# A two-layer language-model tower on one core: one more token block carried over into the last scan stage

**Trace summary.** The page is one execution under the profiler, slowest core; times in us unless marked ns, Lnnn a source line. Parts: engine busy times, 40 slices in busy tenths (PEclk is TensorE's granted clock), DMA queues, the critical chain, the costliest instruction groups (busy, mean ns, idle before and its releaser), DMA issues.

```text
span 3381.4 us, 32670 instructions
## 1 busy us (share of the span) xinstructions
PE 3001.3 (89%) x9564; PEld 1764.1 (52%) x9564; DVE 2485.6 (74%) x2615; ACT 1624.2 (48%) x2939; POOL 1918.8 (57%) x978
## 2 busy tenths in 40 slices
PE   2699999899799999988999999889999888888788
PEld 1344444587455555864555557645555433333376
DVE  2546544344799997459999965599999499999835
ACT  1331422244577775235666642367777354544322
POOL 6133230000699995008999940199999289898700
PEclk9899999999899999998999999989999999899898
DMA  8423411397022223531222234212222334344252
GB/s 223 75 63 69 89 42 44 134 330 270 22 102 104 104 104 112 201 143 49 100 104 104 104 125 173 103 60 102 104 105 104 110 111 143 110 151 152 76 180 91
DMA packets 139946, 396.31 MB, mean 117 GB/s; under 512 B 15750, under 2 KB 31680, under 8 KB 127424
## 3 DMA queue, kind: packets, MB, share of 16 engines
q1 hardware_dynamic: 130624, 361.45, 30.4%
q0 software_dynamic: 9216, 33.56, 5.0%
HBM read 306.87 MB, written 88.08 MB: 117 GB/s over the span
## 4 chain that ended last, share of the span: by engine, by line
PE 23%; DVE 17%; POOL 9%; issue 8%; ACT 2%; DMA 1%; POOLq 0%; DVEq 0%; SPq 0%; ACTq 0%
DVE l_ps L1994 12%; PE l_ps L1486 12%; POOL l_dBu L1261 6%; DVE l_g L2008 4%; PE l_ps L1456 3%; PE l_ps L1410 3%; PE l_ps L1304 3%; PE l_ps L1367 1%; PE l_ps L1318 1%; POOL l_g L1245 1%; DMA l_w_out_rows<-in_w_out 1%; ACT l_ps L1740 1%; POOL l_s L1253 1%; POOL l_s L1279 0%; ACT L1747 0%
## 5 line engine op out<-in xcount | busy, mean ns | idle before, releaser
L1994 DVE TENSOR_TENSOR_SCAN l_ps<-l_ps,l_dBu 128x512 f32<-128x512 f32 x1024 | 1197.2, 1214 | 20.2 <-ACT l_ps L1740 12.3
L1261 POOL TENSOR_TENSOR l_dBu<-l_s,l_rep 128x2048 f32<-128x2048 f32 x256 | 1168.3, 4564 | 12.8 <-DVE l_ps L1994 12.3
L1456 PE MATMUL l_ps<-l_g,l_ident 128*128 128x512 f32 x1536 | 779.8, 633 | 179.3 <-DVE l_g L2008 178.4
L1740 ACT ACTIVATE l_ps<-l_s,l_cols 128x512 f32<-128x512 f32 x1024 | 684.7, 684 | 395.4 <-DVE l_g L2008 365.0
L2008 DVE TENSOR_TENSOR l_g<-l_ps,l_rep 128x1024 f32<-128x1024 f32 x512 | 626.6, 1224 | 36.6 <-DVE l_ps L1994 0.5
L1318 PE MATMUL l_ps<-l_Th,l_w_in_parts 128*128 128x512 f32 x1536 | 591.9, 442 | 0.1
L1456 PEld LDWEIGHTS l_ps<-l_g,l_ident 128*128 128x128 f32 x1536 | 296.5, 199 | 517.9 <-issue 282.9
L1253 POOL TENSOR_TENSOR l_s<-l_s,shared 128x512 f32<-128x512 f32 x64 | 81.6, 1275 | 647.2 <-DVE l_rep L1969 414.2
L1318 PEld LDWEIGHTS l_ps<-l_Th,l_w_in_parts 128*128 128x128 f32 x1536 | 288.6, 188 | 133.5 <-issue 78.7
L1245 POOL TENSOR_TENSOR l_g<-l_g 128x512 f32<-128x512 f32 x256 | 326.4, 1275 | 36.0 <-DVE l_g L2008 26.8
L1318 PE MATMUL l_ps<-l_Tl,l_w_in_parts 128*128 128x512 f32 x768 | 300.3, 391 | 0.0
(11 more groups left out here) (245 smaller groups left out, 4155.3 us busy)
## 6 DMA issues: line engine op xcount, KB each, us to landing
l_w_in_parts<-w_in_split SPq DMA_DIRECT2D x96, 1024.0 KB, 5.0
l_ring<-in_w_out SPq DMA_DIRECT2D x128, 256.0 KB, 3.1
l_w_out_rows<-in_w_out SPq DMA_DIRECT2D x48, 512.0 KB, 3.7
l_ring<-in_w_in SPq DMA_DIRECT2D x32, 512.0 KB, 5.4
w_in_split<-l_wh SPq DMA_DIRECT2D x32, 512.0 KB, 5.7
w_in_split<-l_wl SPq DMA_DIRECT2D x32, 512.0 KB, 6.8
gates<-l_sg_new SPq DMA_DIRECT2D x64, 256.0 KB, 2.0
l_sg_old<-gates SPq DMA_DIRECT2D x64, 256.0 KB, 2.7
```

The lines of the kernel that those rows point to most:

```text
L1261: nc.gpsimd.tensor_tensor(dBu[:, q % 2, :, :], du[:, par, :].unsqueeze(1).to_broadcast([P, 4, BANK]), rep[:, 4 * q:4 * q + 4, :], ALU.mult)\
L1456: ins = nc.tensor.matmul(ps[:, YB, :], ident[:], g[:, p % 4, n, :], start=(at_ == 0 and n == 0), stop=False)
L1740: nc.scalar.activation(ps[:, HB + n % 4, :], delta[:, par, :], ACT.Exp, scale=column(j, A_0 + n))\
L1994: nc.vector.tensor_tensor_scan(ps[:, HB + n % 4, :], ps[:, HB + n % 4, :], dBu[:, (n // 4) % 2, n % 4, :], 0.0, ALU.mult, ALU.add)\
```

**Timings so far.**

| what | value |
|---|---|
| measured time | 3388.54 us (3383.86 to 3389.24) |
| profiled execution: time / span | 3383.23 us / 3381.4 us |
| PE / PE weight load busy | 3001.3 us (89%) / 1764.1 us (52%) |
| DVE / ACT / POOL busy | 2485.6 (74%) / 1624.2 (48%) / 1918.8 us (57%) |
| mean granted TensorE clock | 0.957 of full |
| one DVE scan, L1994 128x512 | mean 1214 ns, x1024 |
| one DVE product by C, L2008 128x1024 | mean 1224 ns, x512 |

**Reference program.**

```python
# _L1_attn_ref, on _layernorm(h):
    proj = hidden_states @ W_in.T
    u, gate = jnp.split(proj, 2, axis=-1)
    x = jnp.transpose(u, (0, 2, 1))
    x = jax.lax.conv_general_dilated(x, conv_w[:, None, :], window_strides=(1,), padding=[(K - 1, 0)], dimension_numbers=('NCH', 'OIH', 'NCH'), feature_group_count=D)
    u = jax.nn.silu(jnp.transpose(x, (0, 2, 1)) + conv_b)
    ssm_p = u @ Wx.T
    dt, Bm, Cm = jnp.split(ssm_p, [R, R + N], axis=-1)
    dt = _rmsnorm(dt, dt_ln_w)
    Bm = _rmsnorm(Bm, b_ln_w)
    Cm = _rmsnorm(Cm, c_ln_w)
    delta = jax.nn.softplus(dt @ Wdt.T + dt_bias)

    def step(state, xs):
        d_t, B_t, C_t, u_t = xs
        dA = jnp.exp(d_t[..., None] * A)
        state = dA * state + (d_t * u_t)[..., None] * B_t[:, None, :]
        y_t = jnp.einsum('bdn,bn->bd', state, C_t)
        return (state, y_t)
    init = jnp.zeros((hidden_states.shape[0], D, N), hidden_states.dtype)
    xs = (jnp.swapaxes(delta, 0, 1), jnp.swapaxes(Bm, 0, 1), jnp.swapaxes(Cm, 0, 1), jnp.swapaxes(u, 0, 1))
    _, ys = jax.lax.scan(step, init, xs)
    y = jnp.swapaxes(ys, 0, 1) + u * D_param
    y = y * jax.nn.silu(gate)
    return y @ W_out.T
# _L1_ffn_ref, on _layernorm(h): w = ternary * scales (one scale per 128), then
#   einsum('bsi,oi->bso', x, w)
h = h + _L1_attn_ref(_layernorm(h, axis=-1), ...)
h = h + _L1_ffn_ref(_layernorm(h, axis=-1), ...)
```

**Patch.** Unit 1's output phase handles three of its four blocks. The fourth (`MOVED = 1`) goes with unit 2's four through the slots of unit 3's scan stage: five blocks, which start at slots 1, 26, 51, 77 and 102 of 128, each with its 16 `W_out` steps in ten slots and its 8 ternary steps in five. In that stage ScalarE's copy of y, GpSimd's gating, the softplus steps and the store of y move to other places in the tile. The first two rows of y and of `W_out` of unit 3's output phase are loaded into free buffers (`y2`, `w2`) during tile 14. In all output phases the normalised rows X go to the ring's slots 2 and 3 and the buffers of `Hu[0]` and `Hu[1]`, the first two ternary weight rows are loaded and multiplied during the `W_out` products, and their high and low parts are made earlier. In unit 3's, the residual additions, statistics and normalisations of the blocks alternate. Semaphore counts follow the number of blocks.

```diff
-OUT_AT = {2: (0,), 3: (1, 2), 4: (3,), 5: (4, 5), 6: (6,), 7: (7, 8), 9: (9, 10), 10: (11,), 11: (12, 13),
-          12: (14,), 13: (15,)}
-FFN_AT = {26: (16,), 27: (17, 18), 28: (19,), 29: (20, 21), 30: (22,), 31: (23,)}
-TURN_AT = 23
+MOVED = 1
+LATE_FROM = (1, 26, 51, 77, 102)
+O_STEPS = (1, 2, 1, 2, 2, 1, 2, 2, 1, 2)
+TAKE_AT, STATS_AT, STD_AT, NORM_AT, TURN_AT, TURNED_AT = 13, 14, 17, 17, 18, 21
+FFN_FROM, F_STEPS, DONE_AT = 20, (1, 2, 2, 2, 1), 27
+LATE_BLOCKS = [(LATE - 1, t) for t in range(4 - MOVED, 4)] + [(LATE, t) for t in range(4)]
+LATES = len(LATE_BLOCKS)
+
+
+def late_plan():
+
+    steps, at = {}, {}
+
+    def put(slot, name, b):
+        at.setdefault(slot, []).append((name, b))
+
+    for b, s0 in enumerate(LATE_FROM):
+        n = b * STEPS
+        for s, count in [(s0 + k, c) for k, c in enumerate(O_STEPS)] + \
+                        [(s0 + FFN_FROM + k, c) for k, c in enumerate(F_STEPS)]:
+            steps[s] = steps.get(s, ()) + tuple(range(n, n + count))
+            n += count
+        assert n == (b + 1) * STEPS
+        put(s0 + len(O_STEPS) - 1, "summed", b)
+        put(s0 + TAKE_AT, "take", b)
+        put(s0 + STATS_AT, "stats", b)
+        put(s0 + STD_AT, "std", b)
+        put(s0 + NORM_AT, "norm", b)
+        put(s0 + TURN_AT, "turn", b)
+        put(s0 + TURNED_AT, "turned", b)
+        put(s0 + FFN_FROM + len(F_STEPS) - 1, "ffn", b)
+        put(s0 + DONE_AT, "done", b)
+    return steps, at
+
+
+LATE_STEPS, LATE_EVENTS = late_plan()
+
+
+def blocks(K):
+
+    return range(4 - MOVED) if K == LATE - 1 else range(4)
+
...
+        y2 = at("y_first_rows", 16 * KB, [P, 2, BANK], base=xT_at)
+        w2 = at("w_first_rows", 20 * KB, [P, 2, HID], base=xT_at)
...
+        Xn = [ring[:, 2, :], ring[:, 3, :], Hu[0], Hu[1]]
...
+                def keep_y(j):
+
+                    sp.wait_ge(s_y, LAST * DT + j + 1)
+                    sp.dma_start(y_dram[LAST * DT + j, :, :], u[:, j, :]).then_inc(s_ys[j % 2], 16)
 
                 def last_transfers(j):
 
-                    m, tb, part = LAST * DT + j, j // 4, j % 4
-                    steps = late_steps(j)
+                    m = LAST * DT + j
                     if j < DT - 2:
                         sp.wait_ge(s_dl, m + 2)
                         sp.dma_start(w_dt[:], a["w_dt"][j + 2, :, :]).then_inc(s_wdt, 16)
-                    if part == 0 and tb:
-                        late_out(tb - 1)
-                        late_h(tb)
-                    if part == 3 and tb < 3:
-                        late_y(tb + 1)
-                    for n in steps[:len(steps) // 2]:
-                        late_w(2 * n + HALVES)
-                        late_w(2 * n + HALVES + 1)
-                    if j:
-                        sp.wait_ge(s_y, m)
-                        sp.dma_start(y_dram[m - 1, :, :], u[:, j - 1, :]).then_inc(s_ys[1 - j % 2], 16)
-                        if j < DT - 1:
-                            gate_load(LAST, j + 1, 1 - j % 2)
-                    for n in steps[len(steps) // 2:]:
-                        late_w(2 * n + HALVES)
-                        late_w(2 * n + HALVES + 1)
+                    for at_ in range(8):
+                        slot = j * 8 + at_
+                        for _, b in late_events(slot, "done"):
+                            late_out(b)
+                            if b + 1 < LATES:
+                                late_h(b + 1)
+                        for n in LATE_STEPS.get(slot, ()):
+                            late_w(2 * n + HALVES)
+                            late_w(2 * n + HALVES + 1)
+                        for _, b in late_events(slot, "turn"):
+                            if b + 1 < LATES:
+                                late_y(b + 1)
+                        if at_ == 0 and j == DT - 2:
+                            for n in range(2):
+                                sp.wait_ge(s_ys[n], 16 * (LAST * (DT // 2) + 1))
+                                sp.dma_start(y2[:, n, :], y_dram[LAST * DT + n, :, :]).then_inc(s_fin[n], 16)
+                                sp.dma_start(w2[:, n, :], a["w_out"][n, :, :]).then_inc(s_fin[n], 16)
+                        if at_ == 1 and j >= 2:
+                            keep_y(j - 2)
+                            gate_load(LAST, j, j % 2)
 
                 if K == LAST:
                     for j in range(DT):
                         last_transfers(j)
-                    late_out(3)
+                    late_out(LATES - 1)
+                    keep_y(DT - 2)
...
+                def tern_loads(k, I=I):
+                    if k >= 2:
+                        sp.wait_ge(s_wf, I * KT + k - 1)
+                    sp.dma_start(tern[:, k % 2, :].bitcast(I32), a["tern"][k, :, :]).then_inc(s_tern[k % 2], 16)
+                    sp.dma_start(srow[:, k % 2, :], a["scales"][k, :].partition_broadcast(P)).then_inc(s_tern[k % 2], 16)
+
                 for j in range(DT):
                     sp.wait_ge(s_ys[j % 2], 16 * (K * (DT // 2) + j // 2 + 1))
-                    if j >= 2:
+                    if j >= (4 if K == LAST else 2):
                         sp.wait_ge(s_lo, I * DT + j - 1)
-                    sp.dma_start(yr[:, j % 2, :], y_dram[K * DT + j, :, :]).then_inc(s_fin[j % 2], 16)
-                    sp.dma_start(wr[:, j % 4, :], a["w_out"][j, :, :]).then_inc(s_fin[j % 2], 16)
+                    if j >= 2 or K < LAST:
+                        sp.dma_start(yr[:, j % 2, :], y_dram[K * DT + j, :, :]).then_inc(s_fin[j % 2], 16)
+                        sp.dma_start(wr[:, j % 4, :], a["w_out"][j, :, :]).then_inc(s_fin[j % 2], 16)
...
+                    if j == 8:
+                        tern_loads(0)
+                        tern_loads(1)
...
-                    if j % 4 == 1:
+                    if j % 4 == 1 and j // 4 in blocks(K):
...
-                        if q == 2 and early >= 1:
+                        if q == (3 if K == LAST else 2) and early >= 1:
...
-                        if n == 4 and early >= 1:
+                        if n == (7 if K == LAST else 4) and early >= 1:
                             take_y(j - 1)
-                        if 5 <= n < 9 and not last:
-                            softplus(K, j + 1, 1 - par, n - 5)
+                        s0 = 3 if K == LAST else 5
+                        if s0 <= n < s0 + 4 and not last:
+                            softplus(K, j + 1, 1 - par, n - s0)
...
-                    inverse_std(4 + t, v0 + norms_late(K) + n + 1)
+                order = [t for t in H_ORDER if t in blocks(K)]
                 if more:
+                    for n, t in enumerate(order):
+                        inverse_std(4 + t, v0 + n + 1)
                     for t in range(2):
                         transposed(t, Th, x0 + 2 * t, N_PAIR[t])
+                    high_ffn(0)
+                    high_ffn(1)
                     squares(K + 1)
                     transposed(2, Th, x0 + 4, N_PAIR[2])
                     inverse_rms(K + 1)
                     transposed(3, Th, x0 + 6, N_PAIR[3])
                     x0 += 8
-                for n, t in enumerate(H_ORDER):
-                    if n == 3:
-                        high_ffn(0)
-                    transposed(t, xh, x0 + 2 * n, X_PAIR[n] if more else t)
-                for k in range(1, KT):
+                    for n, t in enumerate(order):
+                        transposed(t, xh, x0 + 2 * n, X_PAIR[n])
+                else:
+                    for n, t in enumerate(order[:3]):
+                        inverse_std(4 + t, v0 + LATES + n + 1)
+                    transposed(order[0], xh, x0, order[0])
+                    inverse_std(4 + order[3], v0 + LATES + 4)
+                    transposed(order[1], xh, x0 + 2, order[1])
+                    high_ffn(0)
+                    transposed(order[2], xh, x0 + 4, order[2])
+                    high_ffn(1)
+                    transposed(order[3], xh, x0 + 6, order[3])
+                for k in range(2, KT):
                     high_ffn(k)
 
 
...
                 I = phase(K)
                 v0 = norms_before(K)
                 x0 = 2 * v0
+                def ternary(k, K=K, I=I):
+                    dve.wait_ge(s_tern[k % 2], I * 128 + (k // 2) * 32 + 32)
+                    if k >= 2:
+                        dve.wait_ge(s_fl, I * KT + k - 1)
+                        if K == 0:
+                            dve.wait_ge(s_wfs[k % 2], 16 * (k // 2))
+                    tt_(ring[:, k % 2, :], tern[:, k % 2, :], srow[:, k % 2, :], ALU.mult).then_inc(s_wf, 1)
+
+                def low_ffn(k, I=I):
+                    dve.wait_ge(s_fh, I * KT + k + 1)
+                    if k >= 2:
+                        dve.wait_ge(s_pf, pf_before(I) + k - 1)
+                    low(wl[:, k % 2, :], ring[:, k % 2, :], wh[:, k % 2, :], s_fl)
+
                 for j in range(DT):
                     if j >= 2:
-                        dve.wait_ge(s_po, I * PO + j - 1)
```

(187 more changed lines are left out.)

119 lines of the change are left out of this document (52 added, 67 removed).

**After the run.** Run time went up by 0.93%.

The changed kernel takes 3419.0 us (median of 4 runs, 3415.09 to 3421.94); the kernel before takes 3388.07 us (3383.86 to 3389.24). The ratio is 1.0093, with a 95% interval of 1.0075 to 1.011: it is slower by about 31 us. The profiled execution has a span of 3417.1 us, against 3381.4 us.

What follows compares the result with a forecast made beforehand. The prediction took TensorE to limit unit 1's output phase and VectorE to set unit 3's scan stage. Its terms, -33 + 16 - 6 - 9 = -32 us, gave 3356 us, range 3335 to 3378.

Steps and rivals of the forecast that it cites:

- The later copy of y absorbs part of that: Unit 3's scan stage: moving the copy later absorbs part of the denser bursts' TensorE excess, leaving 2 us per block, 10 in all.
- Most of the fifth block fits into TensorE's idle time: Unit 3's scan stage: VectorE sets the pace, so most of a late block's 42 us fits TensorE's 80.9 us of waiting.
- 16 us for the stage: Unit 3's scan stage grows by about 16 us: about 6 us per block for VectorE's work and wait, 10 for bursts.
- Three blocks in place of four in unit 1's output phase: Unit 1's output phase gains 33 us: 11 from ternary products, 18 from W_out products, 4 from transposes and low parts.
- the limit that I named: Unit 1's W_out products: the two-deep chain of transfer, ScalarE copy and VectorE subtraction hardly keeps up with 4.2 us a row.
- The first rows of unit 3's output: Start of unit 3's output phase: with first rows already loaded, 10.5 us before the products become about 4, gaining 6 us.
- Early ternary weights and the alternating normalisation: Output phases: about 3 us taken out of each of three gaps, 9 us in all.
- The way to a slower time: Unit 3's scan stage: unabsorbed bursts, TensorE clock drops, ScalarE stopped at the copy; 15 us per block, about 3400; slower 0.07.

**Why the prediction was wrong.**

I forecast 3356 us, in a range of 3335 to 3378, from gains of 48 us elsewhere and a cost of 16 us in unit 3's scan stage. The kernel took 3419.0 us against 3388.07.

**The main cause.** In unit 3's scan stage the change moves ScalarE's four softplus parts two decays earlier and its copy of y three decays later (and GpSimd's gating with it). Both are points at which ScalarE and TensorE wait for each other in fixed program order. With this order put back and all the rest of the change kept, five blocks included, the kernel took 3376.1 us: the order alone costs 43 us, more than the 31 us that were lost. Four blocks in place of five, with the new order kept, left the kernel at 3425.0 us. The mechanism is a cycle of two waits. TensorE, behind with late products, comes late to the delta product of the next tile; ScalarE stops at the softplus part that needs it (118.5 us in all) and with it the next decay, so VectorE, which sets the pace of this stage, stops (54.0 us for decays, and 33.9 us for TensorE's sums; 12.3 and 0.5 us before). These 75 us of added waiting account for the 72.8 us by which the stage grew, from 521.7 to 594.5 us. When the delta product is there, ScalarE first goes through four more decays, at VectorE's pace, before it copies y, and TensorE, the late engine, stands still until it does (58.4 us; 0.8 us before). So it starts the next tile's sums late and comes late to the next delta product. The waits persisted when 40% of TensorE's late work was left out: 90.3 us for the delta product and 68.4 us for the copy.

**The step that failed: "The later copy of y absorbs part of that, and I count 2 us per block, 10 in all."** I read the copy as the only point at which ScalarE waits for TensorE, so that moving it would open slack. I did not carry through that the softplus parts, moved ahead of it, depend on a TensorE product that comes right after the last sum of the tile before. ScalarE's stopping point did not move from decay 4 to decay 7 but to decay 3: in the changed kernel it waited 118.5 us there, and hardly at the copy (2.5 us, once, at the end). Nor did I see that the copy frees the bank that TensorE needs, so that TensorE pays for the delay. With the softplus parts in their old place the later copy (and gating) still cost time, 3382.5 us against 3376.1 with both undone, where I had put a gain.

**"Most of the fifth block fits into TensorE's idle time" and 16 us for the stage.** Unit 3's scan stage grew by 72.8 us. With the old order in the tile the fifth block costs 23.5 us (558.6 against 535.1 us), and denser bursts, slots and transfers together another 13.4 us (535.1 against 521.7). That is 37 us where I counted 16. The TensorE work of a block, forecast as 42 us, was 44.6 us (222.8 us for five), nearly as sized, and roughly half of it was hidden, not most. TensorE's 80.9 us of idle time before the change lie between bursts (it was busy for 30.00 us of 2732 to 2762 us, and for 19.13 us of 2793 to 2823), and its backlog in a burst reaches ScalarE within the same tile. The other 35.9 us are the order. Each of these stages is read from one execution, so they hold to a few us.

**Three blocks in place of four in unit 1's output phase, forecast as a gain of 33 us.** The phase gave 27.3 us in all (163.2 to 135.9), and part of that is not the block: with four blocks left in unit 1 and all the rest of the change kept, it took 158.7 us in one kernel and 157.3 in another. So the block itself gave about 23 us. Against the first of these two the ternary products gave their 11 us (45.4 to 34.4), and the transposes and low parts between the two sets of products 1 us (25.6 to 24.6), where I had 4. The `W_out` products were mis-sized: before the change their 16 rows took 88.6 us, of which a quarter is 22 us, as I had it, but with three blocks they took 77.0 us, so 11.6 us came where I had 18. A row takes 4.8 us, not the 4.2 I forecast. TensorE stood still for 7.2 us of these 77 (0.9 before), while rows were in transfer, copy and subtraction, which is the limit that I named. And its granted clock was 0.96 of full on average, against 1.00: three quarters of the 87.65 us that it was busy before are 65.7 us, and it was busy for 69.75, 4 us more.

**The first rows of unit 3's output, 6 us.** They gave 6.5 us: 10.5 us from the last copy of y to the first product became 4.0 us.

**Early ternary weights and the alternating normalisation, 9 us in three gaps.** Unit 0's phase gave 7.7 us, unit 1's 4.5 to 5.9 us by the two kernels that keep four blocks there, and unit 3's 1.4 us (3.0 to 3.9 us in the six other kernels, which have the same unit 3 output). The forecast was too low, and the distribution uneven.

**The way to a slower time.** I had named one, with a chance of 0.07 for any slower time: bursts not absorbed, ScalarE stopped at the copy of y, 15 us more per block, about 3400 us. ScalarE's stop is what happened, but at the softplus part, and with a return path to TensorE. It does not go with the number of blocks: 45.0 us with four, 35.9 us with five. And a drop of TensorE's clock is not needed for it: between 2710 and 2970 us the granted clock was 0.93 and 0.96 of full in two windows after, against 0.89 and 0.92 before, and VectorE was already short of work there (105.75 and 109.97 us busy in windows of 130 us, against 122.37 and 120.98). From 2970 to 3200 us it was lower than before, 0.87 and 0.89 against 0.92 and 0.90; what that added is open.

The moved block itself is close to an exchange. With the old order in the tile, five blocks took 3376.1 us (0.9970 of before) and four 3379.2 us (0.9978), with intervals that overlap: about 23 us gained in unit 1 against 23.5 us lost in unit 3.

ScalarE's stop held back a decay that could have run. The Trainium skill, page "Perfetto Trace Analysis", section "Tensor Engine Instruction (MATMUL, LD_WEIGHTS)", says that ScalarE, VectorE and GpSimd are strict first-in, first-out, where TensorE can pull weight loads ahead. The trace agrees for ScalarE: in the changed kernel the decay that starts at 2729.15 us had its bank free about 9 us earlier, after VectorE's product of 2718.92 us (1.23 us long), and came right behind the softplus part that waited for TensorE.

**What to carry to other kernels.**

Before moving an instruction earlier in an engine's order, look up what it waits for: slack in front of an engine is set by its first instruction that depends on the late engine, not by the one that was moved away. Where two engines wait for each other, give first what the late engine needs: TensorE was behind, and the copy that frees its bank was put behind four decays, which cost more than the stall it was to avoid. Idle time summed over a stage (80.9 us of TensorE) is no room for 45 us of work unless the buffers between the engines are deep enough to carry a burst; here about half was hidden.

**What the runs showed of the hardware that was not expected.**

With a quarter fewer products per row, the `W_out` products of unit 1 came to wait for transfers: two 512 KB rows of `W_out` landed in 4.5 and 8.6 us on the chain of waits, while the stretch of 2023 to 2088 us moved 249 GB/s; before, 2025 to 2108 us moved 186 GB/s and TensorE hardly waited.

TensorE's clock fell with the new gaps. TensorE had run at a granted clock of 1.00 (2.4 GHz), stood still for 3.25 us (2019.82 to 2023.07 us), and from 2024.29 to 2026.85 us the granted clock was 0.50 (1.2 GHz); from 2026.85 to 2033.40 us it was 0.97. After its other gap of this length, 3.20 us before 2057.85 us, it was 0.50 again (2058 to 2060 us). Not every gap did this: TensorE also stood still for 2.92 us before the first `W_out` product, and the clock over the next 8.5 us was 1.00. With unit 1's fourth block left in place TensorE was busy for 87.63 of 87.68 us of these products, at 1.00. So a quarter of the products, taken away, gave back little more than half of a quarter of the time: 11.6 us of 22.
